# A split-precision linear layer with adapters: h turned on VectorE, high halves first, and two plain pairs instead of three in front of the seven-product form

### What is the reference?

```python
result = jnp.einsum('bsd,od->bso', x, base_weight) + base_bias
A = lora_A_w[adapter_ids]
Bw = lora_B_w[adapter_ids]
h = jnp.einsum('bsd,brd->bsr', x, A)
lora_out = jnp.einsum('bsr,bor->bso', h, Bw)
result = result + lora_out
x = x + result
```

### Which lines change?

One plain pair less runs in front of the seven-product form, and the first two of these pairs are written out ahead of the loop. h is transposed by VectorE in blocks of 32 x 32 (`h_back`); ScalarE rounds it with the mask as a per-partition scale (`h_high`) and copies the blocks into place in `h_stat` with eight small copies; VectorE forms the rest, and ScalarE spreads that with four more. The two transposes on TensorE, their identity and the 128-wide mask go. In the seven-product pair the high halves of `edge` and `main` come first, tile by tile, then those of `right`. At the start TensorE begins on a panel's high half when that is there. The order of work ahead of the loop is new on ScalarE and VectorE.

```diff
-PLAIN = 3
+PLAIN = 2
@@ pairs
-            one_pair(PLAIN, 1, PLAIN // 2, True, True)
+            one_pair(PLAIN, 0, PLAIN // 2, True, True)
+            one_pair(PLAIN + 1, 1, PLAIN // 2, True, True)
@@ scalar
+            def high_h(p, t):
+                act.wait_ge(h_is_turned, 2 * p + t + 1)
+                nc.scalar.activation(h_high[:, t, :], h_back[:, t, :], mybir.ActivationFunctionType.Copy,
+                                     scale=own[:, :]).then_inc(h_high_ready, 1)
+                act.wait_ge(h_high_ready, 2 * p + t + 1)
+                for part in (0, 2):
+                    for g in range(NQ):
+                        nc.scalar.copy(h_stat[Q * part:Q * part + Q, t, Q * g:Q * g + Q],
+                                       h_high[Q * g:Q * g + Q, t, :].bitcast(F32))
+            def spread_rest(p, t):
+                act.wait_ge(h_rest_ready, 2 * p + t + 1)
+                for g in range(NQ):
+                    ins = nc.scalar.copy(h_stat[Q:2 * Q, t, Q * g:Q * g + Q], h_rest[Q * g:Q * g + Q, t, :].bitcast(F32))
+                ins.then_inc(h_stat_ready, 1)
...
             keep_h_low(0, 0)
+            high_h(0, 0)
+            high_x(1, 1, 0, False)
             high_b(0, 0, True)
             high_b(0, 1, True)
-            high_x(1, 1, 0, False)
+            spread_rest(0, 0)
             high_x(1, 1, 1, False)
...
+            high_a_again(2)
+            keep_first(1, 1)
+            keep_second(1, 1)
+            high_b(2, 0)
+            high_b(2, 1)
@@ tensor, start
-            pe.wait_ge(w_ready, 2)
-            pe.wait_ge(xl_ready, 1)
+            pe.wait_ge(xh_ready, 1)
             right_group(0, 0)
...
-            plain_pair(1, 1, first_lora)
-            plain_pair(2, 0, lambda t: None)
+            plain_pair(1, 1, lambda t: lora(0, t))
@@ tensor, a seven-product pair
+                for t in range(2):
+                    for k in range(KT):
+                        mm = edge_high(SKEW, b, t, k)
+                    mm.then_inc(h_done[t], 1)
+                    for k in range(KT):
+                        main_high(SKEW, b, t, k)
                 pe.wait_ge(first_ready, p)
                 for t in range(2):
                     for k in range(KT):
                         right_high(b, t, k)
-                        main_high(SKEW, b, t, k)
-                        mm = edge_high(SKEW, b, t, k)
-                        if t == 1 and k == 4:
-                            turn_h(p, 0, prod[0][0:3 * Q, 0:P])
-                    mm.then_inc(h_done[t], 1)
@@ vector
-            def split_h(p, t):
+            def turn_h(p, t):
                 dve.wait_ge(h_low_kept, 2 * p + t + 1)
                 nc.vector.tensor_tensor(h_sum[:, t, :], edge[t][:, lay(p).high_at[t]], h_low[:, t, :],
                                         ALU.add).then_inc(h_summed, 1)
                 dve.wait_ge(h_summed, 2 * p + t + 1)
-                nc.vector.tensor_copy(h_split[:, t, 0, :], h_sum[:, t, :])
-                nc.vector.tensor_copy(h_split[:, t, 2, :], h_sum[:, t, :]).then_inc(h_high_ready, 1)
+                nc.vector.transpose(h_back[:, t, :], h_sum[:, t, :]).then_inc(h_is_turned, 1)
+            def low_h(p, t):
                 dve.wait_ge(h_high_ready, 2 * p + t + 1)
-                nc.vector.tensor_tensor(h_split[:, t, 1, :], h_sum[:, t, :], h_split[:, t, 2, :].bitcast(F32),
-                                        ALU.subtract).then_inc(h_split_ready, 1)
-            def keep_own(p, t, turned):
-                dve.wait_ge(h_is_turned, 2 * p + t + 1)
-                nc.vector.tensor_tensor(h_stat[0:3 * Q, t], turned, own[0:3 * Q, :], ALU.mult).then_inc(h_stat_ready, 1)
+                nc.vector.scalar_tensor_tensor(h_rest[:, t, :], h_back[:, t, :], own[:, :], h_high[:, t, :].bitcast(F32),
+                                               ALU.mult, ALU.subtract).then_inc(h_rest_ready, 1)
@@ vector, ahead of the loop, behind the second table's first half
+            turn_x(2, 0)
+            turn_x(2, 1)
+            second_table(1)
+            turn_h(1, 0)
+            third_table(0)
+            low_h(1, 0)
+            turn_h(1, 1)
+            turn_a(2, 0)
+            turn_a(2, 1)
+            low_h(1, 1)
+            sums(2, 0, False)
+            third_table(1)
+            fourth_table(0)
+            low_x(2, 0, 0)
+            low_a(2, 0)
+            low_a(2, 1)
+            fourth_table(1)
+            turn_b(2, 0)
+            turn_b(2, 1)
+            low_x(2, 0, 1)
+            low_b(2, 0)
+            low_b(2, 1)
```

More of the change, by code:

```diff
@@ L118, in lora_residual @@
         h_sum = sb("h_sum", [P, 2, Q])
-        h_split = sb("h_split", [P, 2, 3, Q], F32R)
+        h_back = sb("h_back", [P, 2, Q])
+        h_high = sb("h_high", [P, 2, Q], F32R)
+        h_rest = sb("h_rest", [P, 2, Q], F32R)
         h_stat = sb("h_stat", [P, 2, P], F32R)
-        own = sb("own", [P, P])
-        ident = sb("ident", [P, P])
+        own = sb("own", [P, 1])
         ident32 = sb("ident32", [P, Q])
@@ L205, in lora_residual @@
         h_summed = sem("h_summed")
+        h_is_turned = sem("h_is_turned")
         h_high_ready = sem("h_high_ready")
-        h_split_ready = sem("h_split_ready")
-        h_is_turned = sem("h_is_turned")
+        h_rest_ready = sem("h_rest_ready")
         h_stat_ready = sem("h_stat_ready")
@@ L350, in _ @@
             load_adapters(3, 1)
[L351 to L360, removed]
             def one_pair(p, b, i, one_more, two_more):
@@ L384, in _ @@
             nc.gpsimd.memset(warm[:, 0:1], 0.0).then_inc(warm_zeroed, 1)
-            for tile in (ident, ident32):
+            for tile in (ident32, own):
                 nc.gpsimd.memset(tile[:, :], 0.0).then_inc(zeroed, 1)
@@ L393, in _ @@
                 pool.wait_ge(ident_ready, q + 1)
-            nc.gpsimd.affine_select(out=ident[:, :], in_=ident[:, :], compare_op=ALU.not_equal, fill=1.0,
-                                    base=0, pattern=[[-1, P]], channel_multiplier=1).then_inc(ident_ready, 1)
-            pool.wait_ge(ident_ready, NQ + 1)
             nc.gpsimd.memset(h_stat[3 * Q:4 * Q, :, :].bitcast(F32), 1.0).then_inc(ones_set, 1)
             pool.wait_ge(ones_set, 1)
[L399 to L407, removed]
+            nc.gpsimd.memset(own[S:P, :], 1.0).then_inc(own_ready, 1)
+            nc.gpsimd.memset(own[0:R, :], 1.0).then_inc(own_ready, 1)
+            nc.gpsimd.memset(own[Q:Q + R, :], 1.0).then_inc(own_ready, 1)
+            pool.wait_ge(own_ready, 3)
+            for g in (2, 3):
+                nc.gpsimd.memset(own[Q * g:Q * g + R, :], 0.0).then_inc(own_ready, 1)
             def add_identity(n):
@@ L533, in _ @@
             high_w(7)
+            act.wait_ge(own_ready, 5)
+            act.wait_ge(ones_set, 1)
             keep_h_low(0, 0)
+            high_h(0, 0)
+            high_x(1, 1, 0, False)
             high_b(0, 0, True)
             high_b(0, 1, True)
-            high_x(1, 1, 0, False)
+            spread_rest(0, 0)
             high_x(1, 1, 1, False)
             keep_h_low(0, 1)
+            high_h(0, 1)
+            spread_rest(0, 1)
             high_a(1, 0)
@@ L545, in _ @@
             high_b(1, 1)
-            keep_h_low(1, 0)
-            keep_h_low(1, 1)
             high_x(2, 0, 0)
             high_x(2, 0, 1)
+            keep_h_low(1, 0)
+            high_h(1, 0)
+            keep_h_low(1, 1)
+            spread_rest(1, 0)
+            high_h(1, 1)
+            spread_rest(1, 1)
+            high_a(2, 0)
+            high_a(2, 1)
+            high_a_again(2)
             keep_first(1, 1)
             keep_second(1, 1)
-            high_a(2, 0)
-            high_a(2, 1)
             high_b(2, 0)
             high_b(2, 1)
[L556 to L566, removed]
             def one_pair(p, b, i, one_more, two_more):
@@ L579, in one_pair @@
                     high_a(p + 1, 0)
+                high_h(p, 0)
                 keep_h_low(p, 1)
+                spread_rest(p, 0)
+                high_h(p, 1)
+                spread_rest(p, 1)
                 if one_more:
@@ L590, in multiply @@
                 return nc.tensor.matmul(bank, stationary, moving, start=first, stop=last, skip_group_check=True)
[L592 to L596, removed]
             def lora(p, t):
@@ L615, in main_low, with edge_low @@
                                 table[:, k, at + g.main_cols[t].start:at + g.main_cols[t].stop], first=k == 0)
-            def edge_low(g, t, table, at, k):
+            def edge_low(g, t, table, at, k, begins=True):
                 start = at + g.main if t == 0 else at - Q
                 return multiply(edge[t][:, g.edge_high[t]], xl[:, t, k, :],
-                                table[:, k, start:start + HALF - g.main + Q], first=k == 0)
+                                table[:, k, start:start + HALF - g.main + Q], first=begins and k == 0)
             def main_high(g, b, t, k):
@@ L632, in plain_edge @@
                 g = lay(p)
```

(124 more changed lines are left out.)

4 lines of the change are left out of this document (removed).

### What does the profiler show before the change?

One profiled execution on the slowest core, in us unless ns is written; L12 is line 12 of the kernel. 1 busy time (PEld: TensorE's weight loads), 2 busy tenths in 40 slices (PEclk: granted clock), 3 DMA queues, 4 the chain that ended last, 5 costly groups with the idle time before them and its releaser, 6 DMA issues.

```text
span 742.8 us, 14013 instructions
## 1 busy us (share of the span) xinstructions
PE 720.9 (97%) x4216; PEld 643.3 (87%) x4216; DVE 571.0 (77%) x1141; ACT 167.8 (23%) x345; POOL 158.3 (21%) x110
## 2 busy tenths in 40 slices
PE   1999999999999999999999999999999999999997
PEld 1989888889888889988888988888888888998886
DVE  5887989777788777788777788777778777778852
ACT  3333232221122221122221122221122221122210
POOL 5300222221122221122221122221122221122210
PEclk9999999999999999999999999999999999999999
DMA  9776677755666655667655667655667655566431
GB/s 205 166 190 210 185 199 207 209 174 159 169 176 201 190 167 160 164 178 202 193 165 162 159 181 201 194 169 160 155 183 198 197 168 163 151 189 193 142 127 57
DMA packets 124004, 130.32 MB, mean 175 GB/s; under 512 B 13393, under 2 KB 107602, under 8 KB 123986
## 3 DMA queue, kind: packets, MB, share of 16 engines
q1 hardware_dynamic: 123986, 130.10, 62.0%
HBM read 79.70 MB, written 50.33 MB: 175 GB/s over the span
## 4 chain that ended last, share of the span: by engine, by line
PE 93%; DVE 4%; issue 1%; SPq 1%; ACT 1%; DMA 1%; POOL 0%; DVEq 0%; ACTq 0%
PE prod L590 29%; PE right L590 25%; PE main L590 19%; PE edge L590 18%; PE prod L595 1%; DVE t L910 1%; DVE x_turned L791 1%; DMA w_raw<-in_L_cond_base_weight 1%; SPq L238 0%; DVE t L915 0%; DVE t L886 0%; DVE b_turned L841 0%; POOL w_raw L415 0%; SPq L253 0%; DVE res L890 0%
## 5 line engine op out<-in xcount | busy, mean ns | idle before, releaser
L590 PE MATMUL right<-wh,xh 128*128 128x512 f32 (+1 forms) x512 | 199.3, 394 | 15.6 <-DVE t L886 15.6
L590 PE MATMUL prod<-t,s 128*128 128x512 f32 x696 | 162.8, 390 | 0.4 <-DVE res L1017 0.4
L456 POOL TENSOR_TENSOR s<-xl,s 128x1024 fp32r<-128x1024 f32 x29 | 70.8, 2440 | 399.2 <-PE right L590 389.9
L590 PEld LDWEIGHTS prod<-t,s 128*128 128x128 f32 x696 | 130.6, 188 | 27.9 <-DVE res L1017 0.9
L590 PE MATMUL edge<-wh,xh 128*128 128x288 f32 (+1 forms) x512 | 144.4, 295 | 0.0
L590 PE MATMUL main<-wh,xh 128*128 128x288 f32 (+1 forms) x512 | 144.0, 295 | 0.0
L590 PEld LDWEIGHTS edge<-wh,xh 128*128 128x128 f32 x512 | 94.4, 188 | 20.4
L590 PEld LDWEIGHTS right<-wh,xh 128*128 128x128 f32 x512 | 97.3, 190 | 16.4 <-DVE t L886 15.6
L447 POOL TENSOR_TENSOR s<-xh 128x1024 fp32r<-128x1024 f32 x29 | 70.7, 2437 | 147.5 <-PE prod L590 94.0
L590 PEld LDWEIGHTS main<-wh,xh 128*128 128x128 f32 x512 | 93.5, 189 | 0.0
L495 ACT COPY h_low<-edge 128x32 f32<-128x32 f32 x64 | 11.9, 185 | 340.9 <-PE edge L590 340.9
(11 more groups left out here) (91 smaller groups left out, 1038.9 us busy)
## 6 DMA issues: line engine op xcount, KB each, us to landing
x_raw<-in_x SPq DMA_DIRECT2D x256, 128.0 KB, 3.3
out<-res SPq DMA_DIRECT2D x64, 512.0 KB, 3.0
b_moving<-b_bounce SPq DMA_DIRECT2D x192, 128.0 KB, 3.1
b_bounce<-b_split SPq DMA_DIRECT2D x64, 256.0 KB, 2.3
a_raw<-in_L_cond_lora_A_w SPq DMA_DIRECT2D x128, 64.0 KB
b_raw<-in_L_cond_lora_B_w SPq DMA_DIRECT2D x128, 64.0 KB, 1.9
w_raw<-in_L_cond_base_weight SPq DMA_DIRECT2D x16, 128.0 KB, 3.8
w_raw<-in_L_cond_base_weight SPq DMA_DIRECT2D x8, 256.0 KB, 7.7
```

The costliest lines, as they stand in the source:

```text
L456: nc.gpsimd.tensor_tensor(s4[:, :, :], xl[:, 0].bitcast(F32), s2[:, :, :].bitcast(F32), ALU.subtract).then_inc(s4_ready, 1)
L590: return nc.tensor.matmul(bank, stationary, moving, start=first, stop=last, skip_group_check=True)
```

### How long did it take before?

| what | before |
|---|---|
| time, median of 3 runs | 744.89 us (744.29 to 745.19) |
| the profiled execution's own time | 744.53 us |
| its span | 742.8 us |
| TensorE busy / weight loads | 720.9 us (97%) / 643.3 us |
| VectorE busy | 571.0 us (77%) |
| ScalarE / GpSimd busy | 167.8 us (23%) / 158.3 us (21%) |
| TensorE's idle time before its first matmul | 15.58 us |
| VectorE: turning a pair's x / its low rest, ahead of the loop | 2.36 us / 2.33 us |
| VectorE: turning and splitting a pair's adapters A and B, ahead of the loop | 0.88 + 0.81 + 1.17 + 0.76 us |
| VectorE: half a table (t1, t2) | 2.29 us |
| VectorE: both halves of t4 / of t3 | 4.49 us / 6.66 us |

### What happened to the run time?

Run time went up by 1.3%.

The kernel after takes 754.15 us (753.09 to 754.91, 4 runs) against 744.74 us for the kernel before in the same sitting: a ratio of 1.0126, 95% interval 1.0114 to 1.0138. It is slower by 9.4 us.

What follows compares the result with a forecast made beforehand. The prediction took TensorE to bound the loop and VectorE the stretch ahead of it. 744.9 us plus 5.2 for the later start less 6.5 in the loop gave near 743.6; it predicted 743.5 us, range 738.5 to 748.

Steps and rivals of the forecast that it cites:

- That VectorE bounds the start, and TensorE sits idle there: Ahead of the loop, VectorE making all four tables sets the pace; TensorE idles 7 to 9 us before its fourth product.
- That VectorE's addition would end near 82.3 us: In the first seven-product pair: 16 us less VectorE time after the last weight panel, so the addition ends near 82.3 us.
- That the next pair would follow 22.0 us later: Next pair's fourth product starts at 82.5 + 22.0 = 104.5 against 98.69: the start is 5 to 6 us later.
- That ScalarE's small copies would not matter: The new h chain through VectorE and ScalarE takes some 3 to 4 us, its use follows 6 us later: no wait.
- ScalarE's copy of the first product: In the first seven-product pair, ScalarE might hold TensorE, otherwise through its third product at about 73 us.
- That the earlier start of TensorE would be lost in the wait: Starting on high halves, TensorE begins near 11 us rather than 15.6, a lead lost in the wait for VectorE.
- That the loop would gain 6.5 us: Two transposes of h fewer per loop pair save 0.23 us a pair, 6.5 us over the 28 pairs behind the addition.
- The transpose among the high halves: In the loop on TensorE, one transpose of h beside three matmuls costs 0.11 us.
- the new order of high halves: In the seven-product pair, the new order moves no columns; no gain was counted for it.
- The sum itself: Whole kernel: 744.9 + 5.2 for the later start - 6.5 for the loop, near 743.6 us.
- The way to slower: The long wait lets TensorE's clock drop and ScalarE's small copies delay turned x, 3 us more: 746.8 us; slower 0.25.
- The seven-product pair itself: In front, one plain pair becomes a seven-product one, by which TensorE would gain 3 us.

### Why was the prediction wrong?

The prediction was 743.5 us, in a range of 738.5 to 748; the kernel took 754.15 us against 744.74, slower by 9.4.

**The main cause** is that only two plain pairs stand in front of the seven-product form. They give VectorE too little time for the tables and for the adapters of the third and fourth pair, and TensorE waits for it. Two plain pairs alone, put into the kernel before with the new order of work, took 760.48 us, 15.4 us more than before; the rest of the change with three plain pairs took 740.41 us, 4.7 us less. The larger part of the loss hangs on one thing: the loads of the adapters stand too late on the DMA queue. With only these moved forward, the changed kernel took 742.94 us, 11.2 us less. That is most of the 13.7 us between the changed kernel and the one with three plain pairs.

**That VectorE bounds the start, and TensorE sits idle there:** right. I had an idle time of 7 to 9 us in the first seven-product pair, ahead of its fourth product, which needs an addition of VectorE. There TensorE waited 6.35 us ahead of its third product, which then ran at half clock and took 3.42 us instead of 1.98, and another 0.17 us for the addition: somewhat less idle time than I had. With most of the third table left out as well as the adapters early, the time fell by a further 3.3 us to 739.64, so VectorE's work counts.

**That VectorE's addition would end near 82.3 us: the step that failed first.** It ended at 87.74. I had taken VectorE's time from the kernel before, 64.1 us from the last weight panel to this addition, less 12 us of busy time and 4 of its 6.5 idle us, as if idle time shrank with the work. The busy time fell by 10.8 us (56.8 to 46.0), nearly as I had it. The idle time did not fall at all: 7.3 us in both kernels, all gaps counted. The loads of the third pair's A were issued when they had been before (61.23 and 65.22 us, before 60.68 and 64.66), behind a read-back of B and a store, and VectorE now came to them earlier: it waited 4.1 us for this data and not 1.29. GpSimd's subtraction over 128 x 1,024 made two small subtractions of VectorE take 2.91 us together instead of 0.76; before, the same work of the fourth pair had already taken 2.00 us in this stretch.

**That the next pair would follow 22.0 us later: the step that failed most.** From fourth product to fourth product it was 29.3 us (87.79 to about 117.1), so that the start was 18.4 us later than before (98.69) and not 5.2. I had looked at the wait for VectorE at one place and taken the pair behind it as undisturbed. VectorE then waited 2.95 and 3.69 us for A's data of the fourth pair. These loads stand behind the write of the third pair's B, which itself waits for VectorE: the lateness fed itself. VectorE came to the pair's h at 103 us, TensorE stood 5.00 us for it, and the product behind that took 3.31 us to the next start, at half clock, instead of 1.84. With the loads forward all three are gone: the waits for A, the wait for h and the slow product behind it.

**That ScalarE's small copies would not matter:** right for the loop, though the chain for h takes 4.8 us there and not 3 to 4: h is in place 1.9 us before it is wanted. Ahead of the loop it was too generous. A first kernel with three plain pairs and the new chain took 742.55 us with VectorE waiting for ScalarE behind these copies, and a better order of the same work, with earlier waits of TensorE loosened, 740.41. With two plain pairs TensorE waited 5.00 us for h with the new chain and 3.40 with the old one, and the fourth pair started 2.7 us later. ScalarE's copy of the first product, which I had named as what might hold TensorE, does end TensorE's longest wait, and yet it is not the cause of the loss: put ahead of B's high halves, it let the third product start at once, the fourth waited 9.74 us for VectorE instead, and the time was 752.95 us.

**That the earlier start of TensorE would be lost in the wait:** it was lost sooner. TensorE begins 4.6 us earlier, and the first product into `main` starts 0.5 us later than before (29.44 against 28.93 us). No run takes this apart.

**That the loop would gain 6.5 us: right in kind, too small.** From the fourth pair on it was 9.6 us: 0.31 us in each of 29 pairs, and the wait of 0.43 us for VectorE that the fourth pair no longer has. I had 0.23 us in 28 pairs. The transpose among the high halves costs 0.11 us, as predicted, the one in the last product 0.13, and the new order of high halves, which I had at nothing, gives about 0.06 (7.89 us against 8.06 less 0.11).

**The sum itself** has two slips of under 1 us each. The adapters' work adds up to 3.6 us and not 3.9, and 104.5 against 98.69 is 5.8 us and not 5.2. Neither changes the outcome.

**The way to slower** that I gave, a falling clock and late x, 746.8 us, had one part of the truth. TensorE's clock was at half in several stretches (the granted clock was 0.68 from 72.4 to 77.8 us, 0.57 from 84.2 to 87.6, 0.56 from 106.7 to 111.6, as a mean that mixes 2.4 and 1.2 GHz), always behind a wait. Only the last fell where nothing else held TensorE, some 2 us: 4.84 us from h to the next pair's start, and 2.80 in the loop. The Trainium skill, "TensorE: Matmul & The Clock Gate", section "What's actually happening", has the throttled state as the default and activity as what releases it; the trace agrees, with eight matmuls of 512 columns in 3.42 us behind a wait of 6.35 us and in 1.98 us in the loop. What I did not have was data that came late because of the order of the queue. In this kernel's trace nothing was issued on that queue from 73.6 to 84.6 us while the write of B waited for VectorE, 10.9 us. The Trainium skill, "DMA: Bandwidth & Descriptors", section "Anatomy of one DMA — SWDGE (gpsimd) path", says of semaphore waits that they happen on the issuing sequencer before dispatch. This kernel's queue is another path, and its trace shows the same.

The seven-product pair itself is worth about what I took it for, 2 to 3 us less than a plain one: 22.2 us, against 25.6 for the third pair of the kernel before (67.07 to 92.63), 1.0 of them a wait. Here that gained nothing, as VectorE bounded the start.

### What carries over to other kernels?

When a pipeline's start is shortened, lay out the engine that prepares the tables in full, with the DMA queue's order beside it, and carry the timeline through the second pair behind the join: a load behind a write that waits for the late engine turns one delay into two. An engine's idle time in the old trace is no reserve unless what ended it also moves. Where one stretch bounds and the rest does not, try the parts of a change apart: here the turn of h, the new orders and the earlier start gained 4.7 us together, and the shorter start lost 15.4 us by itself.

### What did the runs show of the hardware?

- An operation of VectorE beside one of GpSimd can take far longer than alone, and a tiny one too. In the kernel before with two plain pairs, a cast of 128 x 32 took 2.13 us where the next took 0.17, while GpSimd's subtraction ran from 58.74 to 61.98; the cast ended at 62.02. In the changed kernel half of the third table took 4.14 us and the other half 2.28: GpSimd's subtraction ended at 61.31, and the first half ran on for 2.16 us, about what it takes alone. The Trainium skill, "SBUF — State Buffer", section "Who interferes with whom", has a pair of ports that VectorE and GpSimd share under an exclusive lock, which a cast can take, and for which an operation with two inputs in SBUF contends with a GpSimd operation that reads SBUF; the trace agrees, in that the cast ended with GpSimd's operation and the table's half as long behind it as it takes alone.

```profile
58.74 3.24 POOL L438 TENSOR_TENSOR s<-xh 128x1024 fp32r<-128x1024 f32 x1 [28.82 <-ACT xh L466]
59.89 2.13 DVE L842 CAST h_split<-h_sum 128x32 fp32r<-128x32 f32 x1
61.94 0.17 DVE L843 CAST h_split<-h_sum 128x32 fp32r<-128x32 f32 x1
```

- Copies of 32 x 32 on ScalarE cost 0.22 us each and do not overlap: eight take 1.80 us. A copy of 128 x 32 takes 0.19. ScalarE's busy time rose from 167.8 to 355.1 us, nearly all by these, and in the loop TensorE never waited for them.
